# Order of four pieces of work in the prologue of a state-space layer

**Trace summary.** The page is one execution under the profiler, slowest core; times in us unless marked ns, Lnnn a source line. Parts: engine busy times, 40 slices in busy tenths (PEclk is TensorE's granted clock), DMA queues, the critical chain, the costliest instruction groups (busy, mean ns, idle before and its releaser), DMA issues. The chain is left out here.

```text
span 833.7 us, 15931 instructions
## 1 busy us (share of the span) xinstructions
PE 746.8 (90%) x5114; PEld 547.7 (66%) x5114; DVE 619.6 (74%) x1728; ACT 531.0 (64%) x1023; POOL 556.2 (67%) x920
## 2 busy tenths in 40 slices
PE   3589999999999897999779799899979999979997
PEld 2578888888888775666644566566645565546665
DVE  3568877787788548888568787887888777668885
ACT  3244344434543236988548788788978688848886
POOL 1567666776677504777724697588758876777775
PEclk9689999999999899999759899999999999999999
DMA  4341131112111102000200000000000000000112
GB/s 126 82 134 46 50 77 34 30 30 48 39 30 30 29 15 102 0 1 0 78 3 7 1 1 9 1 1 5 7 1 1 9 1 1 1 1 27 51 51 77
DMA packets 59996, 25.83 MB, mean 31 GB/s; under 512 B 22288, under 2 KB 59152, under 8 KB 59664
## 3 DMA queue, kind: packets, MB, share of 16 engines
q1 hardware_dynamic: 59920, 24.90, 11.2%
HBM read 15.26 MB, written 9.63 MB: 30 GB/s over the span
## 5 line engine op out<-in xcount | busy, mean ns | idle before, releaser
L1503 DVE SCALAR_TENSOR_TENSOR arena<-bank,convw_sb,arena 128x510 f32<-128x510 f32 (+2 forms) x192 | 142.5, 745 | 31.9 <-ACT arena L973 27.2
L721 POOL TENSOR_TENSOR arena<-arena 128x768 f32<-128x768 f32 x64 | 114.8, 1814 | 12.8 <-ACT arena L1000 12.6
L701 POOL TENSOR_TENSOR arena<-ff,arena 128x512 f16<-128x512 f32 x64 | 73.6, 1159 | 28.7 <-ACT arena L938 26.6
L1970 PE MATMUL bank<-xnT,win_sb 128*128 128x512 f32 x128 | 73.9, 661 | 2.7 <-DVE arena L1503 2.7
L632 POOL TENSOR_TENSOR leafV<-leafV,leaf_tmp 32x14 f32<-32x14 f32 (+6 forms) x224 | 62.4, 278 | 17.6
L830 ACT ACTIVATE ff<-bank 128x256 f32<-128x256 f32 (+2 forms) x80 | 34.0, 424 | 57.6 <-PE bank L1658 35.3
L1324 DVE SCALAR_TENSOR_TENSOR ff<-bank,ff 128x512 f32<-128x512 f32 x96 | 64.5, 684 | 7.3 <-ACT ff L933 6.3
L933 ACT ACTIVATE ff<-bank 128x512 f32<-128x512 f32 x96 | 56.2, 587 | 18.4 <-PE bank L1886 18.0
L815 ACT ACTIVATE xnT<-bank 128x512 f32<-128x512 f32 x34 | 20.3, 597 | 73.3 <-PE bank L1645 73.3
L628 POOL TENSOR_TENSOR leaf_tmp<-leafV 32x14 f32<-32x14 f32 (+6 forms) x224 | 55.8, 249 | 16.4
L994 ACT ACTIVATE arena<-bank 128x384 f32<-128x384 f32 x128 | 59.8, 492 | 9.3 <-PE bank L1990 8.5
(11 more groups left out here) (216 smaller groups left out, 2162.5 us busy)
## 6 DMA issues: line engine op xcount, KB each, us to landing
LT_dram<-arena SPq DMA_DIRECT2D x16, 256.0 KB, 2.3
ff<-R_dram SPq DMA_DIRECT2D x16, 256.0 KB, 2.8
out<-x_all SPq DMA_DIRECT2D x8, 512.0 KB, 3.2
x_all<-in_L_attn_a_x SPq DMA_DIRECT2D x7, 512.0 KB, 5.6
slabs<-in_tables SPq DMA_DIRECT2D x2, 1024.0 KB, 6.0
ff<-in_tables SPq DMA_DIRECT2D x2, 768.0 KB, 4.3
x_all<-in_L_attn_a_x SPq DMA_DIRECT2D x2, 256.0 KB, 3.7
R_dram<-tab SPq DMA_DIRECT2D x2, 256.0 KB, 6.7
```

What stands on the lines that cost most here:

```text
L701: nc.gpsimd.tensor_tensor(of_block(hl[u], j), hidT[u][:, j, :], of_block(hh[u], j), ALU.subtract).then_inc(hl_done[u], 1)
L721: nc.gpsimd.tensor_tensor(score[h], cb[g % 2], hgam[h], ALU.mult).then_inc(score_done, 1)
L1503: nc.vector.scalar_tensor_tensor(acc_of[:, :, s:SEQ], src_of[:, :, 0:SEQ - s], convw_sb[:, r, TAPS - 1 - s:TAPS - s], acc_of[:, :, s:SEQ], ...
L1970: mm(conv_bank[r % 2][:, :], win_sb[:, INNER + r * P:INNER + (r + 1) * P], xnT[b % XNT_SETS][:, :], start=True, stop=True).then_inc(conv_m ...
```

**Old kernel.**

| what | us |
|---|---|
| time before, median of 3 runs | 834.76 (832.9 to 836.47) |
| the profiled execution's own time | 835.77 |
| its span in the profile | 833.7 |
| TensorE (PE) busy | 746.8 (90%) |
| VectorE (DVE) busy | 619.6 (74%) |
| GpSimd (POOL) busy | 556.2 (67%) |
| ScalarE (ACT) busy | 531.0 (64%) |
| PE busy between 420 and 430 us, mean granted clock | 7.92 of 10.00, 0.67 |
| PE busy between 430 and 440 us, mean granted clock | 8.96 of 10.00, 0.59 |

**Task.**

```python
x = x + attention(layernorm(x), ...)
x = x + ffn(layernorm(x), w_gate, w_up, w_down)
x = x + state_space(layernorm(x), ...)
x = x + ffn(layernorm(x), w_gate, w_up, w_down)

# state_space, chunks of 32 positions, 4 heads of 64, state of 128
zxbcdt = hidden_states @ W_in
z, xBC, dt = split(zxbcdt)
xBC = silu(causal_dwconv(xBC, conv_w, conv_b))      # 4 taps
x, Bm, Cm = split(xBC)
dt = softplus(dt + dt_bias)
A = -exp(A_log)
y = ssd(x, dt, A, Bm, Cm) + x * D                    # decays from cumulative sums of dt * A
y = y * silu(z)
y = y * rsqrt(mean(y * y) + eps) * norm_w
return y @ W_out
```

**Change tried.** Four pieces change places in the lists of three engines; no instruction is added or taken away. On ScalarE the normalisation of the second pair ahead (groups 4 and 5) and the exponential of dt come ahead of the first tap of block 0. On VectorE the shift of the third pair (group 6) comes ahead of softplus, and the bias of dt for groups 4 to 6 moves from between the taps of block 0 and block 1 to behind the split in pieces. On TensorE the convolution matmul of block 2 comes ahead of the wait for the chunk sums and the dt matmuls of groups 4 to 6.

```diff
             normalise_ahead(1)
             feature_major_ahead(2)
             feature_major_ahead(3)
-            first_tap(0, 0)
             normalise_ahead(2)
             exp_of_quad(0)
+            first_tap(0, 0)
             feature_major_ahead(4)
             feature_major_ahead(5)
             first_tap(0, 1)
@@ VectorE
             dve.wait_ge(prep_done, INNER_BLOCKS + 4)
+            shifts_ahead(3)
             softplus_middle(0)
             softplus_series(0, 0, 6)
             softplus_end(0)
-            shifts_ahead(3)
             chunk_sums(0)
             taps(0, 0)
-            with_bias(QUAD, DT_LEAD + 1 - QUAD)
             taps(0, 1)
             running_sums(0)
             split_first()
+            with_bias(QUAD, DT_LEAD + 1 - QUAD)
             taps(0, 2)
             taps(0, 3)
@@ TensorE
             steps_to_rows(0)
             turn_ahead(6)
+            conv(0, 2)
             pe.wait_ge(chain_step, CSUM_AT)
             of_token(4)
             of_token(5)
             of_token(6)
-            conv(0, 2)
             conv(0, 3)
             pe.wait_ge(z_done, done(DT_LEAD))
             gate(0, 1)
```

**Estimate beforehand.** The prediction took the prologue's path through VectorE, ending at the product at 440.79 us, as the bound. A lead of 2.6 us, halfway between 1.7 and 3.4, gave 834.8 - 2.6 = 832.2 us, between 829.6 and 835.2.

**After the run.** Change in run time: -0.41%.

The kernel became faster: 833.50 us median of 20 runs (830.48 to 838.50) against 836.62 us (832.90 to 841.95) for the kernel before, measured beside it. The ratio is 0.9959, with a 95% interval of 0.9944 to 0.9975. By the ratio that is 3.4 us less, between 2.1 and 4.7 us (the two medians differ by 3.12 us). The profiled execution took 833.99 us, with a span of 832.0 us.

The account below looks back on a forecast made before the run.

Parts of the forecast that it names:

- Softplus starts 3.5 us sooner: Prologue, VectorE: with normalisation and exponential in ScalarE's 5.61 us idle time, softplus starts some 3.5 us sooner; moved shift costs 0.16.
- The chunk sums gain only 2.6 us: Prologue: the transposition of dt waits on TensorE behind the second convolution matmul, so chunk sums gain only about 2.6 us.
- the lead grows to 3.5 to 3.9 us: Prologue, VectorE: without the 2.09 us idle, running sums and pieces come 3.9 us sooner, last taps about 3.5 us.
- TensorE takes part back: Prologue's end: 3.9 us of dt matmuls, block 3 and two gates at clock 0.50 reduce the 3.9 us lead.
- Halfway between 1.7 and 3.4 us: Prologue's last product: 1.7 us sooner if the clock stays low, about 3.4 if it rises earlier; 2.6 passes into the loop.
- The clock as the way to the other side: Loop's first groups: TensorE's new wait, about 1 us, sets the clock low, giving 837 us; chance of slower 0.07.

**Why the prediction was right, and where it was not.**

The change was forecast at 0.3% less, 832.2 us with 829.6 to 835.2; measured were 833.50 us and 0.41% less, with 0.25% to 0.56% as the interval. Time and direction held. The account of where the gain arises held for its first half only.

**The cause.** The gain comes from ScalarE's order. With the normalisation of groups 4 and 5 and the exponential of dt ahead of the first tap, and nothing else changed, the kernel took 0.9957 of before (0.9933 to 0.9981), as the whole change did with 0.9959 (0.9944 to 0.9975). In the traces that order alone shortens the way from the first bias of dt to the first product of tokens and dt from 24.09 us to 21.87 and 21.84 us in two executions. The whole change took 21.68 and 22.71 us. The later bias and the convolution matmul moved without it gave 1.0010 (0.9991 to 1.0029) and a longer way, 24.77 us. The fourth piece, the shift, was not moved alone.

**Softplus starts 3.5 us sooner.** Right. The wait of 3.74 us on VectorE went, and softplus started 0.84 us after the first bias instead of 4.41 us, 3.57 us sooner. ScalarE had been idle 5.61 us ahead of a first tap, and held two pieces behind it that could have run in that time.

**The chunk sums gain only 2.6 us, as the transposition of dt stands behind TensorE's second convolution matmul.** Right in part. They gained 3.0 us (8.85 us after the first bias before, 5.84 us after). The exponential moved alone shows the mechanism: softplus came early, but VectorE then waited 2.82 us for the transposition, the kernel's time stayed at 0.9998 (0.9979 to 1.0016), and only 1.16 us were won by the first product. With the normalisation moved as well, TensorE's turn of groups 4 and 5 no longer waits 1.73 us. How much the normalisation would bring alone was not measured.

One price was too small. The moved shift was put at 0.16 us, its own time. With ScalarE's order alone the chunk sums gained 3.45 us, 0.44 us more than with the whole change. In every trace with the shift moved, GpSimd's share of the next normalisation (1.78 us), which can then start earlier, runs beside the softplus series on VectorE, and the series takes 1.86 or 1.87 us instead of 1.52, the instruction behind it 0.39 or 0.40 instead of 0.23. In two of the three the transposition then waited 0.42 us for VectorE and not behind the convolution matmul.

**Without the wait for the later bias (2.09 us) the lead grows to 3.5 to 3.9 us.** On VectorE this came out as forecast, or better: both sets of taps ran in one piece, the running sums came 4.8 us sooner and the last taps ended 3.4 us sooner (20.79 us after the first bias, against 24.17). What failed is the step from there to the first product. The convolution matmul of block 2, moved ahead of the dt matmuls, put a wait on TensorE for block 0's taps: 1.24 us in one execution and 1.46 us in another, and 1.77 us where ScalarE's order was the old one. The prediction named this wait, of about 1 us, but only as what might lower the clock in the loop; the sum had it at nothing. With it, TensorE came to its gates only 0.78 us sooner than before (17.42 us after the first bias against 18.20), where ScalarE's order alone brought it there 2.22 us sooner (15.98), and the first product, which in the kernel before had no wait ahead of it, now waited 0.89 and 1.91 us for TensorE. Against ScalarE's order alone (21.87 and 21.84 us) the rest of the change thus won 0.19 us in one execution and lost 0.87 us in the other, and the two moves by themselves cost 0.68 us. The later bias was not worthless by itself: with the convolution matmul put back and all else as in the whole change, the way to the first product was 19.30 us, 4.79 us less than before, in one execution.

**TensorE takes part back: 3.9 us of dt matmuls, block 3 and the gates at the low clock.** The mechanism was right, the size too small. The 3.86 us of before were partly run at a high clock (0.99 from 426 to 428 us). Behind the new wait, all 24 matmuls met the low level and took 5.12 us, in both executions and with the bias and convolution matmul changed alone too. Block 2's matmul put back behind them cut the way to the first product by 2.38 us, in one execution in which the clock also rose early, at about 431 us; the kernel's time was then 0.9948 (0.9931 to 0.9966), which isn't clear of the whole change.

**Halfway between 1.7 and 3.4 us: 2.6 us.** The lower figure was for a clock that stays low, the upper for one that rises earlier. The traces show 1.38 us in the execution where it rose at about 439 us (24.09 - 22.71), and 2.41 us in the one where it rose at 436 us. So both ends, and 2.6 us between them, were too much, because of the wait and the longer dt matmuls. That the timed gain of 3.4 us (2.1 to 4.7) came out larger than these two, and so near the forecast, is in part luck and is not explained in full. To the last product of the loop the two executions are 2.0 and 3.0 us ahead of the one trace of before, just below that interval and inside it; the difference between them arises in the loop.

**The clock as the way to the other side.** The new wait was to set the clock low in the first groups of the loop. That did not turn the result, and what low stretch the loop has does not come from this wait: TensorE's clock fell to 0.50 around 460 us in the traces of all these kernels, also in that of before (6.8 us long), and 13.6 us, as long as in any of them, came with ScalarE's order alone, which has no such wait. But it is as large as the gain. With ScalarE's order alone, the same kernel stayed low for 13.6 us in one execution and 10.2 us in another, and the way from the first to the fourth product took 34.43 and 32.59 us. The first of these gave back in the loop all of its 2.22 us. That trace alone, read to the last product (315.2 us against 314.4), would have judged it useless; ten timed runs did not tell it from the whole change.

The Trainium skill, on its page "TensorE: Matmul & The Clock Gate", in Part 1 on the clock gate, says that the throttled level is the default and that activity releases it. No run here isolates that. It also says that the same kernel has a different number of slow matmuls from one run to another. This case agrees: 13.6 and 10.2 us at the low level with the same instructions.

**What to carry to other kernels.**

Where an engine works off a fixed list, look for one that is idle at the head of a ready piece, and move up both what the consumer waits for and what the engine in between waits for; one of the two alone can bring much less, as the exponential alone shows: 1.16 us on the way to the first product instead of 2.22. A wait that disappears on one engine is a gain only if the final consumer doesn't hang on another: read, at the end of the stage, who releases it, and subtract what the new order makes that engine wait. Moves that seem to belong together are worth measuring apart: here one of two took back what the other gave. For gains of two or three microseconds, compare distances between two marks in the trace stage by stage, in more than one execution, before the total is believed.

**What the runs showed of the hardware.**

TensorE ran long stretches without a gap at 0.50. After the change it was busy 10.00 of 10.00 us from 426 to 436 us before the clock rose. Ahead of that, from 422 to 426 us, it had been granted 0.88 and 0.97 while it was busy only 1.48 of 4.00 us: that rise came at the end of dense work and was in part spent on waiting. So it mattered here what ran while the clock was up: the same 24 entries of 128x4 for groups 4 to 6 took 3.22, 3.86, 4.18, 4.39, 4.44 and 5.12 us in the traces of this study.

VectorE's softplus series, six instructions of 128x64, took 1.52 or 1.53 us while GpSimd ran none of its 128x128 normalisations, and 1.86 or 1.87 us while it did.
